# Attention units of a fused layer: the order of the maxima's products and the visit of the values on TensorE

## What was changed

In each unit the items of the maxima are issued before the visit of the values instead of after it. No instruction is added or removed.

```diff
                             score(s, x)
+                            for k in items_at(x):
+                                if k < NG * NMI:
+                                    max_item(s, k)
+                                elif not last:
+                                    max_item(s + 1, k - NG * NMI)
                             for y in weighs_at(x):
                                 if y >= 0:
                                     weigh(s, par, y)
                                 elif tiles:
                                     weigh(s - 1, 1 - par, NG * NSET + y)
-                            for k in items_at(x):
-                                if k < NG * NMI:
-                                    max_item(s, k)
-                                elif not last:
-                                    max_item(s + 1, k - NG * NMI)
```

## What the kernel has to compute

```python
x = x + mamba(layernorm(x))                     # width 512, a scan over the rows
x = x + ffn(layernorm(x))                       # x and weight rounded in blocks of 32, 256x256
# attention
qkv = layernorm(x) @ W_attn + b_attn
att = einsum('bhqd,bhkd->bhqk', q, k) / sqrt(16)
att = softmax(where(causal, att, -inf))
x = x + einsum('bhqk,bhkd->bhqd', att, v) @ W_proj + b_proj
x = x + ffn(layernorm(x))
```

## The kernel as it stood

| | |
|---|---|
| time, median of 3 runs | 3718.07 us (3715.8 to 3719.61) |
| time of the profiled execution | 3712.89 us |
| its span in the profile | 3710.7 us |
| TensorE (PE) matmuls busy | 3473.4 us, 94% |
| VectorE (DVE) busy | 3202.4 us, 86% |
| ScalarE (ACT) busy | 2378.8 us, 64% |
| L1557, reduces of the maxima on DVE, 2432 | 1445.1 us |
| L1213, the maxima's products on PE | 852.2 us |
| L1235, the scores on PE | 729.8 us |
| L1252, the visits of the values on PE | 570.3 us |

### Its profile

One profiled execution on the slowest core, in us unless ns is written; L12 is line 12 of the kernel. 1 busy time (PEld: TensorE's weight loads), 2 busy tenths in 40 slices (PEclk: granted clock), 3 DMA queues, 4 the chain that ended last, 5 costly groups with the idle time before them and its releaser, 6 DMA issues.

```text
span 3710.7 us, 61783 instructions
## 1 busy us (share of the span) xinstructions
PE 3473.4 (94%) x21447; PEld 1904.5 (51%) x21704; DVE 3202.4 (86%) x5936; ACT 2378.8 (64%) x4226; POOL 517.1 (14%) x652
## 2 busy tenths in 40 slices
PE   6999999999999996799999999999999999999997
PEld 3555555555555554344455455455445545545544
DVE  6899999999999987688988988988988898898895
ACT  5566666666666663276666766766666666676674
POOL 0000000000000000112222212221221222221123
PEclk8999999999999998799999999999999999999999
DMA  2122222222222212644444434443344344443311
GB/s 82 40 81 92 88 88 80 88 80 80 83 80 80 80 69 80 122 70 77 75 75 76 71 68 71 76 85 55 70 87 75 59 76 75 76 76 73 61 30 46
DMA packets 160087, 278.15 MB, mean 75 GB/s; under 512 B 26928, under 2 KB 77360, under 8 KB 151664
## 3 DMA queue, kind: packets, MB, share of 16 engines
q1 hardware_dynamic: 159856, 275.08, 32.6%
HBM read 172.24 MB, written 101.71 MB: 74 GB/s over the span
## 4 chain that ended last, share of the span: by engine, by line
PE 42%; DVE 12%; ACT 3%; issue 2%; POOL 0%; DMA 0%; SPq 0%; another core or an unknown queue 0%; DVEq 0%; POOLq 0%; ACTq 0%
PE ps L1252 12%; PE ps L1213 11%; PE ps L1235 9%; DVE m_part L1557 8%; PE ps L1278 3%; PE ps L1295 3%; PE ps L1217 2%; ACT prob L1436 2%; ACT xn_c L1454 1%; PE ps L1261 1%; PE ps L1286 1%; DVE xn_c L283 1%; DVE xq_c L278 0%; DVE qs_c L269 0%; PE ps L1269 0%
## 5 line engine op out<-in xcount | busy, mean ns | idle before, releaser
L1436 ACT ACTIVATE prob<-ps 128x512 f32<-128x512 f32 (+1 forms) x2432 | 1270.7, 581 | 668.3 <-PE ps L1235 503.1
L1557 DVE TENSOR_REDUCE m_part<-ps 128x1 f32<-128x512 f32 (+3 forms) x2432 | 1445.1, 653 | 236.6 <-PE ps L1217 129.5
L1213 PE MATMUL ps<-k_stack,q_stack 96*128 96x512 bf16 (+3 forms) x3072 | 852.2, 332 | 66.6 <-DVE m_part L1557 34.6
L1235 PE MATMUL ps<-q_stack,k_stack 128*128 128x512 bf16 x2815 | 729.8, 321 | 7.4 <-ACT prob L1436 1.1
L1252 PE MATMUL ps<-prob,v_sb 128*17 128x512 f32 (+3 forms) x6144 | 570.3, 489 | 22.8 <-issue 4.3
L1520 POOL TENSOR_SCALAR_AFFINE_SELECT prob<-prob 128x512 f32<-128x512 f32 x512 | 333.3, 663 | 1624.2 <-ACT prob L1436 1624.2
L533 PE MATMUL ps<-xt,w_in_sb 128*128 128x512 f32 x1024 | 465.3, 602 | 29.7 <-ACT xc_pad L766 24.7
L1213 PEld LDWEIGHTS ps<-k_stack,q_stack 96*128 96x128 bf16 x3072 | 288.8, 98 | 385.0 <-DVE m_part L1557 233.2
L1235 PEld LDWEIGHTS ps<-q_stack,k_stack 128*128 128x128 bf16 x3072 | 268.4, 97 | 251.4 <-ACT prob L1436 77.7
L1217 PE MATMUL ps<-mask_qk,ident_h 128*128 128x128 bf16 x2048 | 396.5, 222 | 0.0
L533 PEld LDWEIGHTS ps<-xt,w_in_sb 128*128 128x128 f32 x1024 | 190.5, 192 | 263.4 <-issue 208.0
(11 more groups left out here) (139 smaller groups left out, 4261.0 us busy)
## 6 DMA issues: line engine op xcount, KB each, us to landing
parts_dram<-part SPq DMA_DIRECT2D x192, 256.0 KB, 2.1
q_stack<-parts_dram SPq DMA_DIRECT2D x384, 128.0 KB, 4.5
k_stack<-parts_dram SPq DMA_DIRECT2D x384, 128.0 KB, 6.9
v_dram<-v_aug SPq DMA_DIRECT2D x16, 1088.0 KB, 4.2
v_sb<-v_dram SPq DMA_DIRECT2D x16, 1088.0 KB, 6.1
x_ahead<-in_L_attn_a_x SPq DMA_DIRECT2D x16, 1024.0 KB, 6.3
x_res<-in_L_attn_a_x SPq DMA_DIRECT2D x16, 1024.0 KB, 7.5
mid_dram<-x_mid SPq DMA_DIRECT2D x16, 1024.0 KB, 5.0
```

Of the source, the lines that this page charges most:

```text
L1213: last = nc.tensor.matmul(out_cols, q_stack[0:STACK, h, qt * P:(qt + 1) * P], k_stack[0:STACK, h, seg * BANK:seg * BANK + w], start=True, ...
L1235: last = nc.tensor.matmul(ps[:, E_BANK[x % 3], m * w:(m + 1) * w], k_stack[:, h, kb * P:(kb + 1) * P], q_stack[:, h, q0:q0 + w], start=Tru ...
L1436: nc.scalar.activation(prob[:, y % PROBS, j * PACK[i]:(j + 1) * PACK[i], 0:w], ps[:, E_BANK[x % 3], 0:PACK[i] * w].rearrange("p (h q) -> p ...
L1557: nc.vector.tensor_reduce(m_part[:, seg, j:j + heads, qt], src, axis=AX.X, op=ALU.max, negate=True).then_inc(sem["max_read"], 1)
```

## A guess before measuring

The prediction took TensorE to bound the attention stage, with VectorE the next limit. Losses of 0.65 us less gains of 0.5 gave 0.15 us a group, times 64 about 9 us: 3727 us, range 3698 to 3748.

## Measured

The edit cost 1.7% of the run time.

The changed kernel takes 3780.29 us (median of 4 runs, 3777.53 to 3781.86) against 3717.39 us: ratio 1.0168, 95% interval 1.0156 to 1.018, or 62.9 us slower. The time is above the range of the prediction.

The account below looks back on a forecast made before the run.

Parts of the forecast that it names:

- A loss at unit 5 of about 0.5 us a group: Unit 5: TensorE stands about 0.4 us for item 20's bank, score 8 may wait 0.2 us more; loss about 0.5 us.
- At unit 28 a loss of 0.15 us: Unit 28: item 3 needs the first of three reduces, over shortly after the visit's old start; loss about 0.15 us.
- a gain of 0.3 us as VectorE gets ahead: Unit 28: VectorE can be up to 0.5 us ahead, so TensorE's later waits for it shrink by perhaps 0.3 us.
- At unit 0 a gain of 0.2 us: Unit 0: the item ahead of the long visit lets VectorE get ahead; TensorE's later waits shrink by perhaps 0.2 us.
- Unit 16 near zero: Unit 16: moving the items ahead of the visit should change the time by near zero.
- The sum, 0.15 us a group, and 3727 us: Whole kernel: 0.65 us lost less 0.5 won is 0.15 us a group, times 64 about 9 us: 3727 us.
- The range, to 3748 us: Whole kernel: predicted time between 3698 and 3748 us.

## Afterwards

### Why the prediction was wrong

The main cause. 3717.39 us became 3780.29, and most of the 62.9 us are TensorE's own waits for banks of the maxima. TensorE works its queue in order. In the kernel before the visit of the values, which needs no such bank, ran while VectorE was still reading the three banks; with the items ahead of it TensorE stands at the item, and the visit comes on top. When the reduces that free these banks were cut to 128 columns in both kernels, so that the moved items hardly held TensorE up any more, the same change cost 13.4 us (3711.27 against 3697.83): some 50 of the 62.9 us hang on those waits, directly or through what they delay. The cut also makes VectorE's work lighter in general, so the share is not exact, but the timeline shows TensorE going on without a gap at units 5 and 28.

- **A loss at unit 5 of about 0.5 us a group, through the wait for item 20's bank and ScalarE's late copy.** Right in mechanism, and near in size. The trace gives 0.54 us a group between the first scores of units 5 and 11, and with only unit 5 turned round the kernel took 3758.26 us, 41.5 us over its base of 3716.78. The visit started 1.03 us later (mean), where 0.8 was estimated: item 19 waits too, for more than 0.3 us in the first two of the four groups of a sequence and for some 0.13 in the others. With ScalarE's copy of the W bank put behind the next exponential the changed kernel fell to 3764.41 us and these units kept 0.32 of the 0.54 us. So the larger part is TensorE standing, and 0.15 is the chain through ScalarE. The last 0.07 us the prediction did not have, and that the total came near is partly luck: in the first group of a sequence the slack behind unit 5 took up the whole delay, and 0.27 us appeared at unit 11, because a small VectorE operation ran into GpSimd's mask.
- **At unit 28 a loss of 0.15 us, against a gain of 0.3 us as VectorE gets ahead.** This is the step that failed, and its sign with it: these units got 0.24 us a group longer, and with unit 28 alone turned round the kernel was 15.2 us slower (3731.94). The loss was estimated from the start of the visit to the end of the reduce, 0.13 us; what counts is how long TensorE stands between the score and the item, and the next scores came 0.35 us late. Only 0.10 us of it came back by unit 34, not 0.3: VectorE kept no head start, as the lines below this list show.
- **At unit 0 a gain of 0.2 us.** This failed too: 0.10 us a group lost. In three groups the head start gave TensorE 0.15 us or nothing, and in the fourth, where VectorE had just added a residual, item 13 stood waiting and cost 0.56 us.
- **Unit 16 near zero.** Nearly: 0.13 us a group lost by unit 21, 0.04 back by unit 27.
- **The sum, 0.15 us a group, and 3727 us.** Measured 0.96 us a group. The losses at units 5 and 28 were put at 0.65 and came to some 0.9 (0.54 and 0.35); the gains were put at 0.5 and were next to nothing. A head start of VectorE was priced as if it could be kept. It could not: VectorE ran dry again at the next item, and later on it idles by itself in either kernel, 0.39 us a group at unit 12 in both and 1.03 us before, 1.12 after, at unit 24. The stretches of units 11 to 13 and 35 to 37 are as long as before to within 0.001 us (means). VectorE's idle time ahead of reduces rose from 236.6 to 285.7 us.
- **The range, to 3748 us.** It held for a net loss of up to 0.48 us a group; without the gains even the losses as they were estimated, 0.65 us times 64, give 3760 us, so the range leaned on them too.

The gain at unit 28 failed in two ways. The prediction read its head start off a group whose reduces ended at 2488.47 us and whose item 3 came at 2488.93. There VectorE did not run dry, it had another operation to do until 2489.68:

```profile
2488.46 1.22 DVE L278 SCALAR_TENSOR_TENSOR xq_c<-xn_c,qs_c 128x1024 fp8e4<-128x1024 f32 x1
```

In the other three groups of a sequence it does run dry, and item 3 now fills the gap. But the items of the next unit stand behind the same long visit, so VectorE runs dry again one item later, for 1.09 us instead of 0.78. The second group of another sequence, VectorE in the kernel before, then in the kernel after:

```profile
2387.28 0.21 DVE L1577 COPY m_rows<-ps 64x128 bf16<-64x128 bf16 x1
2388.26 1.02 DVE L1557 TENSOR_REDUCE m_part<-ps 128x1 f32<-128x384 f32 x2 [0.78 <-PE ps L1217]
```

```profile
2416.53 0.54 DVE L1557 TENSOR_REDUCE m_part<-ps 128x1 f32<-128x384 f32 x1
2418.16 1.02 DVE L1557 TENSOR_REDUCE m_part<-ps 128x1 f32<-128x384 f32 x2 [1.09 <-PE ps L1217]
```

### What to carry to other kernels

In an in-order queue put the work that needs no buffer between the release of a buffer and the work that waits for it; moved to the front, the waiting work brings its wait with it, and what stood behind it is late by wait and work. A gain of the kind "the other engine gets its work earlier" counts only until the next point where that engine runs dry anyway, so look for that point in the trace before it goes into the sum. Measure such a wait from the end of the work before it on the waiting engine, not from the start of the instruction that is to be moved.

### What the runs showed of the hardware

In these traces a small VectorE operation with both inputs in SBUF that starts while GpSimd masks `prob` lasts until GpSimd is done. In the kernel before, with only the copy of the W bank one place later, the mask started 0.05 us ahead of a 128x8 `scalar_tensor_tensor` of line 251: it took 0.60 us instead of 0.17 and ended 0.02 us after the mask, fourteen times in the run. The kernel got 7.5 us slower (3724.28 against 3716.78), though the move takes a wait off ScalarE's path. The changed kernel has fourteen such operations of line 253, 0.42 us instead of 0.16, which the kernel before does not have; they make some 4 of its 62.9 us. The reduces from PSUM do not mind: in the kernel before 397 of them started while GpSimd was masking, with a median of 679 ns against 680 ns for the rest. The Trainium skill (SBUF — State Buffer, Who interferes with whom) says that a VectorE instruction with two SBUF inputs contends with a GpSimd instruction that reads SBUF, that whoever starts first keeps the shared ports, and that `tensor_reduce` never contends on trn2; these traces agree, as far as they show it. A change of a quarter of a microsecond on one engine can so move another two into each other, and a control run can lose for a reason that has nothing to do with what it controls.
